# Cross-attention on one core: softmax probabilities transposed by DMA through DRAM instead of by TensorE

**Profiler page.** The page is one execution under the profiler, slowest core; times in us unless marked ns, Lnnn a source line. Parts: engine busy times, 40 slices in busy tenths (PEclk is TensorE's granted clock), DMA queues, the critical chain, the costliest instruction groups (busy, mean ns, idle before and its releaser), DMA issues. The chain is left out here.

```text
span 2666.0 us, 47210 instructions
## 1 busy us (share of the span) xinstructions
PE 2595.6 (97%) x14224; PEld 2301.3 (86%) x14224; DVE 1919.2 (72%) x4557; ACT 1495.6 (56%) x2743; POOL 469.4 (18%) x430
## 2 busy tenths in 40 slices
PE   7887999999999999999999999999999999999999
PEld 6776999999988999999889999998999999986886
DVE  8998777777776777777767777777777777774334
ACT  5664555555565555555655555556555555563221
POOL 5773111111131111111311111113111111100002
PEclk9998999999999999999999999999999999999999
DMA  5455000000031001000310000003000000006410
GB/s 207 181 209 207 19 29 31 31 31 31 31 106 33 32 31 31 31 31 31 106 33 32 31 31 31 31 31 106 33 32 31 31 31 31 31 25 220 168 63 32
DMA packets 101576, 166.84 MB, mean 63 GB/s; under 512 B 6112, under 2 KB 55264, under 8 KB 101504
## 3 DMA queue, kind: packets, MB, share of 16 engines
q1 hardware_dynamic: 101504, 165.92, 18.0%
HBM read 113.47 MB, written 52.43 MB: 62 GB/s over the span
## 5 line engine op out<-in xcount | busy, mean ns | idle before, releaser
L799 PE MATMUL a_s<-a_kT_hl,a_qT_hl 128*128 128x400 f32 (+1 forms) x3072 | 783.5, 368 | 7.4 <-DVE a_chunk_max L658 2.9
L844 PE MATMUL a_o<-a_pT_hl,a_v_hl 128*128 128x512 f32 (+1 forms) x2496 | 720.4, 399 | 1.8 <-DVE a_pT_hl L678 0.8
L589 ACT ACTIVATE a_pT_hl<-a_t 128x512 fp32r<-128x512 f32 (+1 forms) x832 | 488.1, 595 | 279.6 <-PE a_t L819 257.8
L678 DVE TENSOR_TENSOR a_pT_hl<-a_t,a_pT_hl 128x512 fp32r<-128x512 f32 (+1 forms) x832 | 567.2, 685 | 51.1 <-ACT a_pT_hl L589 44.0
L799 PEld LDWEIGHTS a_s<-a_kT_hl,a_qT_hl 128*128 128x128 f32 x3072 | 510.9, 190 | 32.0 <-DVE a_chunk_max L658 17.9
L844 PEld LDWEIGHTS a_o<-a_pT_hl,a_v_hl 128*128 128x128 f32 (+1 forms) x2496 | 458.2, 188 | 61.5 <-DVE a_pT_hl L678 20.6
L658 DVE CUSTOM_DVE_ANT_0 probs<-a_s,a_mask 128x400 f32<-128x400 f32 (+2 forms) x512 | 291.5, 569 | 68.6 <-PE a_s L799 66.7
L658 DVE CUSTOM_DVE_ANT_0 a_probs<-a_s,a_mask 128x400 f32<-128x400 f32 (+2 forms) x512 | 290.2, 573 | 61.9 <-PE a_s L799 53.3
L766 PE MATMUL a_p<-a_ctxT_hl,a_wk_hl 128*128 128x400 f32 (+1 forms) x1536 | 297.1, 349 | 14.1 <-DVE a_ctxT_hl L741 14.1
L766 PEld LDWEIGHTS a_p<-a_ctxT_hl,a_wk_hl 128*128 128x128 f32 x1536 | 279.1, 190 | 20.9 <-issue 14.7
L766 PE MATMUL a_p<-a_ctxT_hl,a_wv_hl 128*128 128x400 f32 (+1 forms) x1536 | 290.3, 348 | 5.0 <-issue 5.0
(11 more groups left out here) (108 smaller groups left out, 2511.1 us busy)
## 6 DMA issues: line engine op xcount, KB each, us to landing
a_qT_hl<-q_scratch SPq DMA_DIRECT2D x64, 512.0 KB, 3.5
q_scratch<-q_out SPq DMA_DIRECT2D x7, 4096.0 KB, 12.4
o_scratch<-a_oT SPq DMA_DIRECT2D x64, 256.0 KB, 2.0
p_o_raw<-o_scratch SPq DMA_DIRECT2D x8, 2048.0 KB, 11.8
q_w_raw<-in_L_xattn_wq SPq DMA_DIRECT2D x8, 1024.0 KB, 14.0
w_raw<-in_L_xattn_wk SPq DMA_DIRECT2D x32, 256.0 KB, 2.9
w_raw<-in_L_xattn_wv SPq DMA_DIRECT2D x32, 256.0 KB, 2.8
p_w_raw<-in_L_xattn_wo SPq DMA_DIRECT2D x8, 1024.0 KB, 5.7
```

Source lines behind the costliest of these rows:

```text
L589: act.activation(pT_hl[0:rows, j % RING, 0, :], bank[0:rows, :], ACT.Copy).then_inc(t_hi, 1)
L678: dve.tensor_tensor(out=dst, in0=src, in1=high.bitcast(F32), op=ALU.subtract).then_inc(t_lo, 1)
L799: last = pe.matmul(s_bank[k % 2][:, 0:width], qT_hl[:, t, a, u * P:(u + 1) * P], kT_hl[:, b, start:start + width], start=i == 0, stop=i == 2)
L844: last = pe.matmul(o_bank[:, :], v_hl[0:rows, a, j, :], pT_hl[0:rows, j % RING, b, :], start=j == 0 and p == 0, stop=j == KTILES - 1 and p ...
```

**Starting point.**

| What | Value |
|---|---|
| Time, median of 3 runs | 2667.89 us (2666.44 to 2668.87) |
| Profiled execution: time, span | 2667.82 us, 2666.0 us |
| Busy in the span: PE, DVE, ACT, POOL | 97%, 72%, 56%, 18% |
| 240 to 2360 us (attention): PE, DVE, ACT, POOL busy | 2106.48, 1573.23, 1262.70, 293.56 us of 2120 |
| 984.5 to 1051.2 us (about one head): PE, DVE, ACT, POOL busy | 66.53, 49.50, 39.92, 7.81 us of 66.70 |
| Granted TensorE clock in attention | 1.00 |
| DMA share and rate in attention | 0.12, 39 GB/s |

**Task.**

```python
# x: (4, 256, 512)   ctx: (4, 1601, 512)   32 query heads, 8 key/value heads, head size 128
def xattn(query, key, value, mask, wq, wk, wv, wo):
    q, k, v = query @ wq, key @ wk, value @ wv            # then split into heads
    q, k = rope(q), rope(k)                               # 4 query heads share one k, v head
    raw = einsum('bhqd,bhkd->bhqk', q, k) / sqrt(128) + mask
    return einsum('bhqk,bhkd->bhqd', softmax(raw), v) @ wo
x = x + xattn(layernorm(x), ctx, ctx, mask, wq, wk, wv, wo)
x = x + ffn_with_lora(layernorm(x))
```

**Patch.** The probabilities (float32) are copied into two 16-bit planes (`halves`), stored in DRAM, and read back through a transposing DMA into `pT`, four key tiles at a time and all four heads together. The high and low splits now read `pT` in SBUF, the low one on GpSimd instead of VectorE. There is one buffer of probabilities instead of two. The stage becomes slots of 16 steps: each step has one score chunk of the next slot; the weighted sum of tiles 0 to 6 runs in the second half of its slot, tiles 7 to 12 in the first steps of the next. Scores are read in pairs of chunks, with four banks of PSUM. The projections are spread, four chunks to a slot, a head ahead. The sum of the rotated keys moves to GpSimd and its low part to VectorE. The refill of the context is shared by ScalarE with GpSimd and by VectorE.

```diff
+        TAIL_J = 7
+        PV_FIRST = STEPS - TAIL_J
+        V_FILL_AT = {1: 0, 3: 1, 5: 2, 7: 3}
+        PROJ_AT = {1: 0, 5: 1, 9: 2, 13: 3}
+        def pv_tile(i):
+            if i >= PV_FIRST:
+                return 0, i - PV_FIRST
+            if i < KTILES - TAIL_J:
+                return 1, TAIL_J + i
+            return None
+        def split_tile(i):
+            if i + 2 < STEPS:
+                return pv_tile(i + 2)
+            return 0, TAIL_J + i + 2 - STEPS
...
+            def store_p(n, t, u):
+                sp.wait_ge(halved[u], (n + 1) * (2 if u == HPG - 1 else 1))
+                sp.dma_start(p_scratch[t, u, :, :, :], halves[:, u % 2, :, :]).then_inc(p_stored[u], 16)
+            def turn_p(n, t, g, heads):
+                tiles = slice(4 * g, min(4 * g + 4, KTILES))
+                for u in heads:
+                    if g == 0:
+                        sp.wait_ge(p_stored[u], 16 * (n + 1) + STORED_CREDIT)
+                        sp.sem_inc(sp_passed, 1)
+                if there(n - 1):
+                    sp.wait_ge(p_lo, (n - 1) * KTILES + tiles.stop)
+                    sp.sem_inc(sp_passed, 1)
+                sp.dma_start_transpose(
+                    pT[:, tiles, heads.start * P:heads.stop * P].bitcast(U16),
+                    p_scratch[t, heads.start:heads.stop, :, :, tiles.start * P:tiles.stop * P].rearrange("u q h k -> (u q h) k")
+                    ).then_inc(pT_in[g], 16)
+            def slot(...):                       # SyncE
+                for i in steps:
...
+                    if i == 3 and here:
+                        store_p(n, t, HPG - 1)
+                    if i == 5 and here:
+                        turn_p(n, t, 0, range(0, HPG))
+                        turn_p(n, t, 1, range(0, HPG))
+                    if i == 6 and here:
+                        turn_p(n, t, 2, range(0, HPG))
+                        turn_p(n, t, 3, range(0, HPG))
...
+                    if i in (8, 12, 15) and ahead:
+                        store_p(n + 1, 1 - t, (8, 12, 15).index(i))
...
+            def low(n, j):                       # GpSimd
+                rows = key_rows(j)
+                pool.wait_ge(p_hi, n * KTILES + j + 1)
+                pool.tensor_tensor(out=pT_hl[0:rows, j % RING, 1, :], in0=pT[0:rows, j, :],
+                                   in1=pT_hl[0:rows, j % RING, 0, :].bitcast(F32), op=ALU.subtract).then_inc(p_lo, 1)
...
+            def halve(n, u, planes):             # ScalarE; VectorE has the same with tensor_copy
+                act.wait_ge(exp_done, n * HPG * 2 + 2 * u + 2)
+                act.wait_ge(p_stored[(u + 2) % HPG], 16 * (n + u // 2) + STORED_CREDIT)
+                act.activation(halves[:, u % 2, planes, 0:SKP],
+                               probs[:, u, :].bitcast(U16).rearrange("p (k h) -> p h k", h=2)[:, planes, :],
+                               ACT.Copy).then_inc(halved[u], 1)
+            def high(n, j):                      # ScalarE
+                rows, group = key_rows(j), j // 4
+                if j % 4 == 0:
+                    act.wait_ge(pT_in[group], 16 * (n + 1))
...
+                act.activation(pT_hl[0:rows, j % RING, 0, :], pT[0:rows, j, :], ACT.Copy).then_inc(p_hi, 1)
+            def slot(...):                       # ScalarE
+                for i in steps:
+                    back, j = split_tile(i) or (0, 0)
+                    if split_tile(i) and there(n - back) and (left >= 0 or back):
+                        high(n - back, j)
...
+                    if i in (1, 2) and here:
+                        exps(n, t, HPG - 1, i - 1)
+                    if i in (5, 6, 9, 10, 13, 14) and ahead:
+                        exps(n + 1, 1 - t, i // 4 - 1, (i - 1) % 4)
+                    if i == 3 and here:
+                        halve(n, HPG - 1, slice(0, 1))
+                    if i == 7 and ahead:
+                        halve(n + 1, 0, slice(0, 2))
...
+            def slot(...):                       # VectorE
...
+                    if i == 3 and here:
+                        halve(n, HPG - 1, slice(1, 2))
+                    if i == 11 and ahead:
+                        halve(n + 1, 1, slice(0, 2))
+                    if i == 15 and ahead:
+                        halve(n + 1, 2, slice(0, 2))
...
-                    for u in range(HPG):
-                        last = pe.transpose(bank[0:rows, u * P:(u + 1) * P], probs[t][:, u, j * P:j * P + rows], ident[:, :])
...
+            def slot(hs, t, steps, left, refilled=None):     # TensorE
+                for i in steps:
+                    if t == 0 and i in V_FILL_AT and left >= 0:
+                        fill(hs, V_FILL_AT[i])
+                    if ahead:
+                        scores(n + 1, 1 - t, hs + t, i)
+                    back, j = pv_tile(i) or (0, 0)
+                    if pv_tile(i) and there(n - back) and (left >= 0 or back):
+                        weighted(n - back, t if back == 0 else 1 - t, hs if back == 0 or t == 1 else hs - 1, j)
+                    if i in PROJ_AT:
...
```

More of the change, by code:

```diff
@@ L387, in attention_stage @@
+        dve_passed, pool_passed, sp_passed = sem("a_dve_passed"), sem("a_pool_passed"), sem("a_sp_passed")
         READ_CREDIT = 2
-        TURN_CREDIT = 1
+        PV_CREDIT = RING
+        CTX_CREDIT = 1
         O_CREDIT = 1
+        STORED_CREDIT = 16
         BLK = 32
[L396 to L401, removed]
@@ new lines, in attention_stage @@
+        PV_FIRST = STEPS - TAIL_J
[11 more added lines that the diff above has]
+            return 0, TAIL_J + i + 2 - STEPS
+        PIECE_AT = [11 + 3 * q // 2 for q in range(PIECES)]
@@ L423, in over_heads @@
             with eng.Fori(0, BATCH - 1) as b:
-                with eng.Fori(0, KVH - 1) as g:
+                with eng.Fori(0, KVH - 2) as g:
                     head(b, g, b * KVH + g, "inner")
-                head(b, KVH - 1, b * KVH + KVH - 1, "next batch")
-            with eng.Fori(0, KVH - 1) as g:
+                head(b, KVH - 2, b * KVH + KVH - 2, "refill")
+                head(b, KVH - 1, b * KVH + KVH - 1, "cross")
+            with eng.Fori(0, KVH - 2) as g:
                 head(BATCH - 1, g, g + (BATCH - 1) * KVH, "inner")
-            head(BATCH - 1, KVH - 1, BATCH * KVH - 1, "end")
+            head(BATCH - 1, KVH - 2, BATCH * KVH - 2, "last but one")
+            head(BATCH - 1, KVH - 1, BATCH * KVH - 1, "last")
+        HEADS_LEFT = {"inner": 2, "refill": 2, "cross": 2, "last but one": 1, "last": 0}
         block = ctx.enter_context(nc.Block())
@@ L467, in prologue @@
                 load_mask(0, 1)
+                sp.wait_ge(wv_lo, 1)
+                load_w(wk, 1)
+                slot(-1, 1, range(STEPS), 2, wg=1)
+                slot(0, 0, range(HALF_STEP), 2)
             def head(b, g, hg, kind):
-                if kind == "end":
-                    sp.wait_ge(k_mul, BATCH * KVH * NCH)
+                left = HEADS_LEFT[kind]
+                nb, ng = (b + 1, 0) if kind == "cross" else (b, g + 1)
+                wg = {"refill": 0, "cross": 1}[kind] if kind in ("refill", "cross") else g + 2
+                refill = b + 1 if kind == "refill" else None
+                if kind == "last":
+                    sp.wait_ge(k_sum, BATCH * KVH * NCH)
                     for n in range(APK):
@@ L503, in head @@
[L503 to L506, removed]
+                slot(hg, 0, range(HALF_STEP, STEPS), left, b, g, nb, ng, wg, refill, 0, kind == "cross")
+                slot(hg, 1, range(STEPS), left, b, g, nb, ng, wg, refill, STEPS, kind == "cross")
+                slot(hg + 1, 0, range(HALF_STEP), left - 1, b, g, nb, ng, wg, refill, 2 * STEPS)
             over_heads(sp, prologue, head)
-            for t in range(QT):
-                sp.wait_ge(o_stored[t], 16 * (BATCH * KVH + 1))
+            sp.wait_ge(o_stored, 16 * BATCH * KVH * QT + STORED_CREDIT)
@@ new lines, in slot @@
+            def slot(hs, t, steps, left, b=0, refill=None, base=0):
+                n = 2 * hs + t
+                for i in steps:
+                    back, j = split_tile(i) or (0, 0)
+                    if split_tile(i) and there(n - back) and (left >= 0 or back):
+                        low(n - back, j)
+                    if i == 4 and t == 0 and left >= 1:
+                        split(wv_hl, wv_hi, wv_lo, hs + 1, 2 * hs + 4, (hs + 1) * 2 * NCH)
+                    if i == 4 and t == 1 and left >= 2:
+                        split(wk_hl, wk_hi, wk_lo, hs + 2, 2 * hs + 5, (hs + 1) * 2 * NCH + NCH)
+                    if t == 0 and i in (4, 8) and left >= 1:
+                        keys_sum(hs + 1, 1 + i // 4)
+                    if t == 1 and i == 12 and left >= 2:
+                        keys_sum(hs + 2, 0)
+                    if t == 0 and i == 0 and left >= 1:
+                        keys_sum(hs + 1, 1)
+                    if refill is not None:
+                        for q in range(0, PIECES, 2):
```

(164 more changed lines are left out.)

495 lines of the change are left out of this document (233 added, 262 removed).

**Estimate beforehand.** It took ScalarE's round, waiting for transposed probabilities, to bound the slot: 26 + 10 - 3 = 33, with semaphores and contention 34 us. 64 slots, 546 us outside attention and some 30 us fill and drain: about 2750, predicted 2760 us (2500 to 3150).

**Effect.** The kernel now needs 10.5% more time.

The changed kernel takes 2950.15 us (2945.59 to 2951.22, four runs) against 2668.05 us before: the ratio is 1.1055, with a 95% interval of 1.1036 to 1.1074. It is 10.6% slower.

The account below looks back on a forecast made before the run.

Parts of the forecast that it names:

- The direction (slower): Whole kernel: the change makes it slower, chance 0.63, against faster 0.34 and within 0.2% 0.03.
- the mechanism that was named: Attention slots: TensorE's saving is given back as waiting for the transposed probabilities, with ScalarE working in order.
- The round trip: Last head's plane copy to first high copy: store about 3.6 us, first transposed group 6 to 7 us.
- 4 us for a plain 1 MB: First transposed group: a plain 1 MB DMA would take about 4 us; 6 to 7 us estimated for the transpose.
- 10 - 3: ScalarE's round: about 10 us of store and transpose, with some 3 us of other work to hide them.
- 26 + 10 - 3 = 33: Slot length: ScalarE's 26 us of work plus 10 us of DMA, minus 3 us hidden, is 33 us.
- with semaphores and contention 34: Slot length: semaphores and contention bring the 33 us to 34 us, 64 times.
- the 33.1 of the forecast: Attention before the change: a half takes about 33.1 us, 64 times, bound by TensorE.
- the 546 us put outside attention: Rest of the kernel: 546 us outside attention, added to 64 slots and some 30 us of fill and drain.
- 28.5 us as the slot: Attention slot if nothing but TensorE bound it: 28.5 us after 4.6 us less transposes; kernel about 2400 us.
- the case that the forecast gave for times past 3000 us: Slot's DMA queue: transposes much slower than plain copies make it the bound, past 3000 us; no separate chance given.
- The other side of the forecast: Transposes at plain-transfer rate: wait 6 us, slot 30 us, kernel 2500 us; faster overall had 0.34.

**Why the prediction was wrong in size.**

The direction (slower) held, and the mechanism that was named, ScalarE standing idle for probabilities that go through DRAM, is the one that the runs show. The size did not: 2760 us was forecast, 3.5% slower, and 2950.15 us, 10.6% slower, was measured.

**The main cause.** Each slot (one query tile of one head group, 64 in the kernel; a half in the kernel before) waits for its own softmax to go to DRAM and come back transposed. With the weighted sums taking the probabilities of the head before, and all stores and transposes kept, a slot went from 37.54 to 31.31 us and the kernel from 2950.15 to 2570.88 us, which is faster than the 2668 us of before. This one wait costs 6.2 us a slot, 64 times. TensorE's transposes, which the change takes away, do not pay for it.

**The round trip was sized well, in part by luck.** The forecast was 3.6 us for the store and 6 to 7 us for the first transposed group, 10 in all, with 3 us of other work to hide it. In a slot of the trace the store takes 3.65 us and the transpose 6.6 us; the median from issue to landing of all transposes is 6.8 us. ScalarE stands idle for the transposes 450.3 us in 64 slots, 7.0 us each, as 10 - 3 says. The store was read from rows. The transpose had no row: between plain copies of other sizes the forecast read 4 us for a plain 1 MB, and put 2 to 3 us on top as an estimate. The profile before has plain loads of 1,024 KB, the weights of the output stage, and they land in 5.7 us (median). So the plain copy was taken as too fast and the extra for transposing as too large, and the two made up for each other.

**The step that failed is the last term of the sum 26 + 10 - 3 = 33, "with semaphores and contention 34".** It took ScalarE as busy whenever it does not wait for the transfer, and left 1 us for everything else. ScalarE waits 3.5 us a slot for TensorE's weighted sums, which free the three buffers of split tiles, and 2.9 us for the row maxima of VectorE, 6.4 us where the forecast had 1. Its busy time was put too high: 620.27 us of 1000 are 23.3 us of a 37.54 us slot, not 26. So 23.3 + 7.0 + 3.5 + 2.9 = 36.7 us, close to the 37.54 measured. The two errors partly cancelled: with the right busy time and 1 us for the rest the forecast would have been 31.3 us, further off. The 6.4 us do not come from the round trip: with the weighted sums on the probabilities of the head before, the same two waits take 214.2 and 264.9 us, 7.5 us a slot. Waits of this kind stood in the profile before too, ScalarE's on TensorE's transposes with 257.8 us, 4.0 us a half, but there TensorE was the bound and they cost nothing. In one slot of the trace one of these waits stands inside the round trip: ScalarE waits 1.63 us for a buffer of the slot before, and copies the last plane only behind it, because its program is in order. The forecast counted one wait of a loop that passes through four engines and a queue. A smaller slip nearly cancels: a half before took 33.6 us from one normalisation to the next, not the 33.1 of the forecast, but the 546 us put outside attention are then too many by about as much in all.

**Of the saving on TensorE only 2.4 us a slot reach the time, even without the wait.** The forecast took 4.6 us off a half and 28.5 us as the slot if only TensorE bound it. TensorE's work came out right: in the run on the probabilities of the head before it is busy for 900.99 us of 1000, which are 28.2 us of a 31.31 us slot. But with no wait for the round trip the slot still takes 31.2 us, against 33.6 us for a half before. TensorE is idle in the rest, 106.1 us over the stage for VectorE's low part of the values and 61.7 us for GpSimd's split of the probabilities. Before, TensorE was busy for 992.61 us of 1000; with the new distribution of work it no longer is.

**The volume of the transposes is not the main cause,** the case that the forecast gave for times past 3000 us. With nine of the thirteen key tiles not transposed the kernel still took 2874.74 us: of the 282 us that the change cost, 75 came back. With the wait for the present softmax gone, leaving out the same nine tiles took the DMA share from 0.98 to 0.58 and the slot only from 31.31 to 31.22 us. The other side of the forecast, transposes at the rate of plain copies and a kernel of 2500 us, was mispriced: a group of 1,024 KB came in 6.6 us in one slot of the trace, where a plain load of that size takes 5.6 (median of the output weights). The transposes are not far from plain loads, but these take longer than the 4 us of the forecast, so the wait did not shrink.

**Taking out one wait brought up the next.** Starting the weighted sums two steps later cut ScalarE's wait for transposes to 142.8 us in all, and made the kernel slower, 2997.65 us, because TensorE then waited 221.5 us for queries whose load stood behind the transposes in the one in-order queue. With that load issued ahead of them the kernel took 2834.49 us. A slot of 35.7 us was left, and which of the remaining waits holds it is open.

**The clock.** The granted clock fell from 0.99 to 0.919 of the full 2.4 GHz, with slow matmuls behind the stall: in one slot TensorE stood idle for 6.27 us, the granted clock was 0.50 (1.2 GHz) for the 1.4 us of matmuls behind it, and the projection that followed took 3.39 us, about 2.35 elsewhere. Matmuls put into the stall raised the mean to 0.966, and the kernel took 2982.55 us instead of 2950.15. A higher mean clock gave nothing back. The slow clock followed the stall and did not cause the loss, as far as that run tells, which still had some slow matmuls behind a shorter stall.

**A page beside this.** The Trainium skill, "DMA: Bandwidth & Descriptors", section "Latency and other measured facts", gives 261 GB/s as a measured rate of transposing DMAs with a strided middle dimension. The trace lies below it: four transposes of a slot, 3.41 MB, hold the queue that issues them for 14.81 us, and the last one lands after that, so the rate is 230 GB/s at most. Whether these transposes are of the kind that the page measured was not tested. The Trainium skill, "Advanced Engine Details and Errata", section "X-Bar Transpose (TRN2)", expects them as fast as regular DMAs, 350 to 400 GB/s. One transpose by itself is not far from a plain load of its size here, 6.6 us against 5.6, but the 350 to 400 GB/s are not reached, and the measurement decides.

**What to carry to other kernels.**

When work moves from the engine that bounds a stage to a transfer, count the whole loop from the last producer to the first consumer, with every in-order program that it crosses, and compare it with the work that the schedule puts in between; the transfer's rate and the DMA's share said little here, as a share of 0.98 cost nothing and a round trip of 10 us cost 6.2 us a slot. To a sum of busy times and one wait add the waits that each engine of the loop has on the others (its rows before the change show such waits, but not which of them will stay: ScalarE's for rotated keys, 265.7 us before, was under 20 us after). And look at what stands behind a long transfer in the same in-order queue: a load that was free to go earlier can become the next wait.

**What the runs showed of the hardware that was not expected.**

SyncE's queue is held for 4.27 us (median) by a transposing DMA, where a plain store holds it 0.35 us. A slot's four, three of 1,024 KB and one of 256 KB, hold it 14.81 us; a load issued behind them pays for it. Durations in ns (min, median, max):

```profile
L498 SPq DMA_TRANSPOSE a_pT<-p_scratch x256: 1185/4271/5752, 292.4 to 2679.7; - x128
L486 SPq DMA_DIRECT2D p_scratch<-a_halves x256: 327/348/1701, 270.6 to 2662.6; - x128
```

VectorE copies 3,208 16-bit elements of stride two in 2.21 us on average (1.82 in the fastest case), ScalarE the same in 2.86 us.

A score chunk of three matmuls takes 0.55 us of TensorE's stream in the kernel after (1029.36 to 1029.91). In the kernel before, behind four transposes, it took 0.64 us, from its start at 1025.54 to the start of the next row:

```profile
1026.18 0.85 PE L844 MATMUL a_o<-a_pT_hl,a_v_hl 128*128 128x512 f32 x3
```

Chunks of that kernel with no transposes ahead take 0.56 us (1005.71 to 1006.27), as in the kernel after. So in these places four transposes cost TensorE's stream about 0.44 us, 0.35 of their own and 0.09 in the chunk behind them, and not the 0.35 that the start of the next group shows.
